# Attention with a quantised projection behind it: maxima in a score bank, values two slots earlier, projections ahead of the scores

## The chip, the cores and the metric

The kernel runs on the eight cores of one Trainium2 chip. Each core works on two of the 16 batches (batch 0 and batch 1 below); the cores exchange nothing. The metric is the device time in microseconds of the slowest core: 74.81 us, the median of three runs from 74.55 to 77.55.

## The reference

For each batch x is 256 x 256, and so is the context. A layer norm, attention of x on the context with 16 heads of 16 columns, and a second stage whose product runs on rows and weights rounded to 127 steps:

```python
q = proj(_layernorm(x), Wq, bq); k = proj(ctx, Wk, bk); v = proj(ctx, Wv, bv)
scores = jnp.einsum('bhqd,bhkd->bhqk', q, k) / jnp.sqrt(dh)
scores = jnp.where(mask == 0, -1e9, scores)
attn = softmax(scores); out = einsum('bhqk,bhkd->bhqd', attn, v) @ Wo.T + bo
x = x + tanh(g_xattn) * out
# lhs = _layernorm(x), rounded by row; rhs rounded by column
acc = dot(round(lhs / lhs_scale), round(rhs / rhs_scale))
x = x + tanh(g_ffn) * acc * lhs_scale * rhs_scale
```

All masks are one in this input; the kernel tests for that and has a second branch of code for the other case.

## The kernel before

Every engine has its own list of instructions, written by hand; semaphores tie them together, and each engine runs its list in order.

**Projections.** K and q of a batch are made transposed (heads on partitions) in PSUM. ScalarE writes a high part, VectorE the rest as a low part (L353, L477). Four transfers per eight heads and per operand place the parts on top of each other in k_stack and q_stack (`stack_k`, `stack_q`, L225 and L218), so that one product over 64 partitions has nearly full precision.

**Scores, twice.** A slot n stands for head n of 32, and each even slot handles a pair of heads. `scores_by_query` (L717) writes the scores of heads n and n+1 with queries on partitions into two of the four banks s1; VectorE takes the maxima over the keys (L506). `transpose_max` (L761) turns the maxima of four heads into a row, ScalarE copies it to max_row (L382). `scores_by_key` writes the same scores with keys on partitions, the maxima added first by a small product (L740), then the product (L745), into two of the three banks s2; ScalarE takes exp into probs (L370). With three banks the next pair needs one bank of the pair before, so it waits for the exp of that pair's first head (`probs_ready`). `values` (L774) multiplies the probs of four heads with v and a column of ones into the bank mix; the result (a strip) is copied to SBUF.

**What sets the order.** `slots` (TensorE), and loops over the same slots on ScalarE and VectorE, place each step by a constant: the by-key scores come LAG = 8 slots behind the by-query scores, the maxima of group g in slot 4g + 4, values in slot 4g + VALUES_AFTER = 4g + 14. In four slots there are so two by-query pairs, two by-key pairs, one transpose of maxima and one set of values. Around it TensorE's list also has v (L659), the x transposes (L671) and q of batch 1 (L633) between the first scores.

**The flag.** `count_zeros` sums what VectorE found in the masks, ScalarE writes it to SBUF, and TensorE loads it and branches (L896, L897) ahead of the first scores.

**The end.** Strips are transposed (L786), divided by the sums (`normalise`, L514, L517), transposed again (L797), copied with the bias (L392), and multiplied by Wo (L817). Then VectorE's `quantise` adds the residual, takes the absolute maximum of each row and rounds (L534 to L555), TensorE transposes (L829), ScalarE makes bf16 (y_q, L396), TensorE multiplies with the rounded weights (L837), and VectorE scales and adds (L575, L579, L588). ScalarE's Square with a sum (L403) gives batch 1's variance, VectorE's `first_variance` that of batch 0.

## Time and profile before

| | |
|---|---|
| median of three runs | 74.81 us |
| the profiled execution | 74.65 us |
| its slowest core's span | 72.9 us (the others 70.5 to 72.8) |
| TensorE busy, of the slowest core | 60.9 us, 84% of the span |
| VectorE, ScalarE, GpSimd busy | 41.6, 34.7, 29.4 us |
| chain that ended last | TensorE 59%, DMA 12%, VectorE 9%, ScalarE 6% |

A busy share is a mean over stages. The granted clock is the share of 2.4 GHz that TensorE got. The chain of waits is followed back from the last instruction, at each step to what released it; in a timeline each row has its start, its length, the instruction, how often it stands there, and in brackets how long the engine was idle before it and what ended that.

### The profile page before, as it was taken

How to read it: one execution, taken by the hardware profiler on the slowest of the kernel's cores; microseconds unless marked ns; L12 is line 12 of the kernel's file. 1: busy time of each engine (PE TensorE's matmuls, PEld its weight loads, DVE VectorE, ACT ScalarE, POOL GpSimd, SP SyncE). 2: the span in 40 equal slices, each digit the busy share in tenths (PEclk: the TensorE clock that was granted, in tenths of full speed). 3: DMA queues.
4: the chain of work that ended last, by engine and by line, in shares of the span. 5: the costliest groups of instructions: out<-in, count | busy, mean ns of one | idle time of the engine just before them, and what ended most of it. 6: DMA issues, size and time to landing. Idle time of an engine off the chain costs nothing.

```text
span 72.9 us, 1392 instructions; the slowest of 8 cores (70.5 to 72.9 us)
## 1 busy us (share of the span) xinstructions
PE 60.9 (84%) x502; PEld 43.8 (60%) x502; DVE 41.6 (57%) x92; ACT 34.7 (48%) x77; POOL 29.4 (40%) x56
## 2 busy tenths in 40 slices
PE   5996899605999999789999999999989997998600
PEld 5995778304855866456566565758658553876200
DVE  0064077981506629998485869860611249959850
ACT  3310135310004240979696969692988444424400
POOL 5932009881000000580200004999998008454900
PEclk9999999985557999999999999999999999999985
DMA  0967998997775005554300000000000000000044
GB/s 8 271 151 250 306 291 298 339 372 204 254 254 180 1 0 188 191 197 87 129 4 9 0 0 4 0 0 9 0 0 0 0 0 0 9 0 4 0 151 155
DMA packets 6489, 7.86 MB, mean 108 GB/s; under 512 B 912, under 2 KB 4880, under 8 KB 6480
## 3 DMA queue, kind: packets, MB, share of 16 engines
q1 hardware_dynamic: 5904, 6.82, 29.6%
q0 software_dynamic: 288, 0.79, 2.9%
q10 hardware_dynamic: 288, 0.14, 0.6%
q8 instruction: 6, 0.10, 0.6%
q14 instruction: 3, 0.02, 0.1%
HBM read 3.02 MB, written 0.52 MB: 49 GB/s over the span
## 4 chain that ended last, share of the span: by engine, by line
PE 59%; DMA 12%; DVE 9%; ACT 6%; POOL 4%; issue 4%; SPq 1%; DVEq 1%; ACTq 0%
PE mix L774 10%; PE s L717 9%; DMA ctx_in<-in_ctx_t 8%; PE s L659 8%; PE s L740 7%; PE s L633 5%; PE s L745 5%; DMA q_stack<-q_lo 4%; PE s L817 4%; POOL k_stack L225 3%; PE mix L761 3%; ACT probs L370 2%; DVE amax L542 2%; DVE neg_max L506 2%; PE s L829 2%
## 5 line engine op out<-in xcount | busy, mean ns | idle before, releaser
L506 DVE TENSOR_REDUCE neg_max<-s 128x4 f32<-128x1024 f32 x16 | 19.4, 1222 | 8.2 <-PE s L717 8.0
L370 ACT ACTIVATE probs<-s 128x512 f32<-128x512 f32 x32 | 17.6, 598 | 7.5 <-PE s L745 7.1
L717 PE MATMUL s<-k_stack,q_stack 64*128 64x256 f32 x64 | 8.6, 350 | 3.3 <-DMA q_stack<-q_lo 3.3
L717 PEld LDWEIGHTS s<-k_stack,q_stack 64*128 64x128 f32 x64 | 5.2, 200 | 7.6 <-issue 7.1
L774 PE MATMUL mix<-probs,v_ones 128*32 128x256 f32 x112 | 7.5, 384 | 0.9 <-ACT probs L370 0.5
L740 PE MATMUL s<-max_row,pick 64*128 64x512 f32 x32 | 7.5, 464 | 0.7 <-ACT v_ones L375 0.4
L666 PE MATMUL s<-const-bfloat16-1.0 128*128 128x128 bf16 x72 | 6.7, 278 | 0.8 <-PEq L941 0.8
L666 PEld LDWEIGHTS s<-const-bfloat16-1.0 128*128 128x128 bf16 x72 | 6.5, 130 | 0.8 <-issue 0.7
L745 PEld LDWEIGHTS s<-q_stack,k_stack 64*128 64x128 f32 x64 | 6.1, 186 | 0.7
L745 PE MATMUL s<-q_stack,k_stack 64*128 64x256 f32 x64 | 6.4, 276 | 0.0
L299 POOL TENSOR_SCALAR rhs_round<-rhs_in,rhs_amax 128x256 f32<-128x256 f32 x2 | 0.9, 478 | 13.1 <-DVE rhs_amax L501 13.1
L659 PE MATMUL s<-wv_in,ctx_in 128*128 128x256 f32 x16 | 5.8, 524 | 0.0
L774 PEld LDWEIGHTS mix<-probs,v_ones 128*32 128x32 f32 x112 | 3.4, 109 | 3.0 <-issue 1.3
L633 PE MATMUL s<-ctx_in,wk_in 128*128 128x256 f32 x16 | 4.0, 384 | 1.0 <-DMA ctx_in<-in_ctx_t 1.0
L514 DVE RECIPROCAL den_inv<-s 128x16 f32<-128x16 f32 (+1 forms) x5 | 1.2, 231 | 6.1 <-PE s L786 6.1
L329 POOL TENSOR_SCALAR xc<-xb,x_mean 128x256 f32<-128x256 f32 x4 | 4.6, 1151 | 0.2
L659 PEld LDWEIGHTS s<-wv_in,ctx_in 128*128 128x128 f32 x16 | 4.0, 260 | 1.0 <-issue 0.2
L740 PEld LDWEIGHTS s<-max_row,pick 64*128 64x128 f32 x32 | 3.0, 184 | 2.4 <-issue 0.9
L375 ACT ACTIVATE v_ones<-s 128x512 f32<-128x512 f32 x2 | 1.2, 594 | 6.8 <-PE s L659 6.8
L353 ACT ACTIVATE k_hi<-s,param 128x256 fp32r<-128x256 f32 x4 | 1.8, 461 | 5.2 <-PE s L633 5.2
L270 POOL TENSOR_TENSOR rstd<-var_eps,neg_half 128x2 f32<-128x2 f32 x4 | 2.8, 712 | 3.3 <-DVE var_eps L568 1.7
L817 PE MATMUL s<-wo_centred,attn_t 128*128 128x257 f32 x16 | 4.1, 387 | 0.0
(105 smaller groups left out, 98.2 us busy)
## 6 DMA issues: line engine op xcount, KB each, us to landing
q_stack<-q_hi SPq DMA_DIRECT2D x7, 128.0 KB, 2.1
q_stack<-q_lo SPq DMA_DIRECT2D x7, 128.0 KB, 2.1
k_stack<-k_hi SPq DMA_DIRECT2D x6, 128.0 KB, 2.7
k_stack<-k_lo SPq DMA_DIRECT2D x6, 128.0 KB, 2.8
x_in<-in_x SPq DMA_DIRECT2D x2, 256.0 KB, 5.6
ctx_in<-in_ctx_t SPq DMA_DIRECT2D x2, 256.0 KB, 6.8
mask_in<-in_mask SPq DMA_DIRECT2D x2, 256.0 KB, 6.9
out<-res SPq DMA_DIRECT2D x3, 128.0 KB, 2.3
```

Source lines behind the costliest of these rows:

```text
L270: pool.tensor_tensor(dst[:], src[:], neg_half[:], ALU.pow).then_inc(done, 1)
L329: pool.tensor_scalar(xc[b][:, t, 0:D], xb[b][:, t], x_mean[b][:, t:t + 1], 0.0, ALU.subtract, ALU.add).then_inc(sm["xc_ready"], 1)
L370: act.activation(probs[:, i % PROBS], s2[i % S2_BANKS][:], ACT.Exp, scale=SCALE).then_inc(sm["probs_ready"], 1)
L506: dve.tensor_reduce(neg_max[:, g, :, c:P:HALF].rearrange("p t j -> p j t"), s1_pairs[m % 2][:], AXX, ALU.max, negate=True).then_inc(sm["s1 ...
L633: last = pe.matmul(dst(n), left(d, n), right(d, n), start=(d == 0), stop=(d == DH - 1))
L659: last = pe.matmul(v_bank[b][:, t], ctx_in[b][:, d, t * P:(t + 1) * P], wv_in[:, d], start=(d == 0), stop=(d == DH - 1))
L666: pe.matmul(bank[:, 0, 0:P], warm, warm, start=True, stop=True)
L717: last = pe.matmul(s1[(i + j) % S1_BANKS][:, qt], qs[b][rows, f, c, qt * P:(qt + 1) * P], ks[b][rows, f, c], start=True, stop=not masked)
L740: pe.matmul(s2[(i + j) % S2_BANKS][:], pick[rows, c % 2], shift[rows], start=True, stop=False, skip_group_check=True)
L745: last = pe.matmul(s2[(i + j) % S2_BANKS][:, kt], ks[b][rows, f, c, kt * P:(kt + 1) * P], qs[b][rows, f, c], start=False, stop=not masked, ...
L774: last = pe.matmul(values_bank[g][STRIP * j:STRIP * (j + 1), 0], va[b][:, kt, h + j], probs[:, (G * g + j) % PROBS, kt], start=(kt == 0), ...
L817: last = pe.matmul(with_mean(t), attn_t[b][:, p, t * P:(t + 1) * P], wo_centred[:, p], start=(b == 0 and p == 0), stop=(p == DH - 1))
```

## The change

Six parts, all in the order of work and the banks:

1. By-key scores come 6 slots behind the by-query scores instead of 8, values in slot 4g + 12 instead of 4g + 14, which is the slot of the maxima too, and behind them.
2. The transposed maxima go to a score bank (s1[3]) in place of a half of mix; every other by-query pair writes that bank and waits for ScalarE's copy of them.
3. TensorE projects k, q and x of both batches and v of batch 0 ahead of the flag and the first scores; v of batch 1 is projected in two halves between them. VectorE takes the moments of batch 1 ahead of q_lo of batch 0.
4. The masks are loaded last of nine loads, not fifth and sixth. The stacks for heads 0 to 7 are issued by SyncE and ScalarE; GpSimd issues none.
5. VectorE copies the first five strips, the rounded weights and attn_t of batch 0, which ScalarE did; ScalarE's Square gives the variance of batch 0 too.
6. At the end batch 0's output projections run ahead of the last values, the last half of attention of batch 1 is transposed and copied tile by tile, and y of batch 0 is transposed behind batch 1's output projection.

**TensorE, between the projection of k of batch 1 and the first by-query scores.** Before:

```order
L633 MATMUL s2_2<-ctx_in1,wk_in 128x256 [waits ctx_loaded1]
L633 MATMUL s2_2<-ctx_in1,wk_in 128x256 x3
L699 MATMUL mix<-any_zero,ones 1x2 [waits ones_ready,mask_flagged]
L896 TENSOR_LOAD flag [waits flag_ready]
L897 COMPARE_AND_BRANCH
L717 MATMUL s1_0<-k_stack0,q_stack0 128x256 [waits q_helped,k_lo_ready,q_stacked0_0,k_stacked0_0]
L717 MATMUL s1_0<-k_stack0,q_stack0 128x256 x3
L659 MATMUL s2_1<-wv_in,ctx_in0 128x256 [waits wv_loaded]
L659 MATMUL s2_1<-wv_in,ctx_in0 128x256 x3
L717 MATMUL s1_1<-k_stack0,q_stack0 128x256 [waits q_lo_ready]
```

and now:

```order
L694 MATMUL s2_0<-ident,xn1 128x128 [waits xn_ready]
L694 MATMUL s2_0<-ident,xn1 128x128 x3
L682 MATMUL s2_1<-wv_in,ctx_in0 128x256 [waits wv_loaded]
L682 MATMUL s2_1<-wv_in,ctx_in0 128x256
L682 MATMUL s2_1<-wv_in,ctx_in0 128x256 [waits wv_loaded]
L682 MATMUL s2_1<-wv_in,ctx_in0 128x256
L720 MATMUL mix<-any_zero,ones 1x2 [waits ones_ready,mask_flagged]
L656 MATMUL s2_2<-xt1,wq_in 128x256 [waits k_lo_ready,xt_ready]
L656 MATMUL s2_2<-xt1,wq_in 128x256 x3
L931 TENSOR_LOAD flag [waits flag_ready]
L932 COMPARE_AND_BRANCH
L738 MATMUL s1_0<-k_stack0,q_stack0 128x256 [waits k_lo_ready,q_stacked0_0,k_stacked0_0]
```

Behind k come x, v and q of other batches; the load of the flag has moved behind q of batch 1, right ahead of the scores.

**TensorE, between two by-key pairs of a group (s1_ rows are by-query scores, s2_ rows by-key scores).** Before:

```order
L717 MATMUL s1_0<-k_stack1,q_stack1 128x256 [waits s1_reduced,q_stacked1_0,k_stacked1_0]
L717 MATMUL s1_0<-k_stack1,q_stack1 128x256 x3
L740 MATMUL s2_2<-max_row0,pick 128x512 [waits probs_ready,max_row_ready]
L740 MATMUL s2_0<-max_row0,pick 128x512
L745 MATMUL s2_2<-q_stack0,k_stack0 128x256
L745 MATMUL s2_0<-q_stack0,k_stack0 128x256
L745 MATMUL s2_2<-q_stack0,k_stack0 128x256
L745 MATMUL s2_0<-q_stack0,k_stack0 128x256
L761 MATMUL mix<-ident,neg_max 128x128 [waits strips_ready,s1_reduced]
L761 MATMUL mix<-ident,neg_max 128x128
L717 MATMUL s1_1<-k_stack1,q_stack1 128x256 [waits s1_reduced]
L717 MATMUL s1_1<-k_stack1,q_stack1 128x256 x3
```

and now:

```order
L738 MATMUL s1_1<-k_stack1,q_stack1 128x256 [waits max_row_ready,s1_reduced]
L738 MATMUL s1_1<-k_stack1,q_stack1 128x256 x3
L762 MATMUL s2_0<-max_row1,pick 128x512 [waits probs_ready,max_row_ready]
L762 MATMUL s2_1<-max_row1,pick 128x512
L767 MATMUL s2_0<-q_stack0,k_stack0 128x256
L767 MATMUL s2_1<-q_stack0,k_stack0 128x256
L767 MATMUL s2_0<-q_stack0,k_stack0 128x256
L767 MATMUL s2_1<-q_stack0,k_stack0 128x256
L738 MATMUL s1_0<-k_stack1,q_stack1 128x256 [waits s1_reduced]
L738 MATMUL s1_0<-k_stack1,q_stack1 128x256 x3
L762 MATMUL s2_2<-max_row1,pick 128x512 [waits probs_ready]
```

Before, the maxima and a by-query pair stood between one by-key pair and the next, and values and a by-query pair after that. Now one by-key pair has only a by-query pair behind it, the other maxima, values and a by-query pair.

**ScalarE, the end.** Before:

```order
L392 ACTIVATE attn_t1<-s1_1,param 128x256 [waits attn_transposed]
L396 ACTIVATE y_q0<-s2_2,neg_magic 128x2x128 [waits y_transposed] x2
L392 ACTIVATE attn_t1<-s2_1,param 128x256 [waits attn_transposed]
L403 ACTIVATE squares,square_sum<-s1_1 128x256 [waits amax_done]
L403 ACTIVATE squares,square_sum<-s1_0 128x256 [waits amax_done]
L396 ACTIVATE y_q1<-s1_0,neg_magic 128x2x128 [waits y_transposed]
L396 ACTIVATE y_q1<-s2_1,neg_magic 128x2x128 [waits y_transposed]
```

and now:

```order
L404 ACTIVATE squares,square_sum0<-centred0 128x256 [waits centred_ready] x2
L383 ACTIVATE attn_t1<-s1_0,param 128x256 [waits attn_transposed]
L388 ACTIVATE attn_t1<-s1_0,param 128x128 [waits last_transposed]
L393 ACTIVATE y_q0<-s1_0,neg_magic 128x2x128 [waits y_transposed] x2
L404 ACTIVATE squares,square_sum1<-s2_0 128x256 [waits squares_done,amax_done]
L404 ACTIVATE squares,square_sum1<-s2_1 128x256 [waits squares_done,amax_done]
L393 ACTIVATE y_q1<-s1_0,neg_magic 128x2x128 [waits y_transposed]
L393 ACTIVATE y_q1<-mix,neg_magic 128x2x128 [waits y_transposed]
```

y_q of batch 0 stood between the two copies of attn_t of batch 1 and long before the Squares. Now both copies precede it, and the Squares of batch 1 follow right behind it.

The core of the diff:

```diff
-LAG = 8
-VALUES_AFTER = 14
+LAG = 6
+VALUES_AFTER = 12
...
+        rhs_bank, spread_bank = s1[0], s1[1][:, 0]
+        max_bank = s1[3][:, 0]
+
+        values_bank = [mix] * (GROUPS - 1) + [s2[2]]
+        strip_bank = [s1[2], s1[0], s1[0], mix, s1[1]]
+        attn_bank = {(0, 0): s1[1][:, 0], (0, 1): s1[1][:, 1], (1, 0): s1[0][:, 0]}
+        last_bank = [s1[0][:, 0], mix[:, 0]]
+        o_bank = [[s1[2], s1[3]], [s2[0], s2[1]]]
+        y_bank = [[s1[1][:, 0], s1[1][:, 1]], [s1[1][:, 0], mix[:, 0]]]
+        ffn_bank = [[s2[2][:, 0], s2[2][:, 1]], [s1[0][:, 0], s1[3][:, 0]]]
...
+        STRIPS = {0: HEADS + 1, 1: HEADS + 2, 2: HEADS + 5}
+        ATTN_SLOT = HEADS + 5
+        RHS_AMAX_SLOT = 12
+        MEANS_SLOT = HEADS - 8
         RHS_SLOT = HEADS - 1
-        X_SLOT, Q_SLOT = 3, 5
-        V_PARTS = {1: (0, (0, 1, 2, 3)), 7: (1, (0, 1, 2, 3))}
-        V_READY = {2: 0, 8: 1}
+        V_SLOTS = {2: 0, 4: 1}
+        V_READY = 5
...
-            sp.dma_start(mask_in[0][:], rows_of(mask[0])).then_inc(mask_loaded[0], 16)
-            sp.dma_start(mask_in[1][:], rows_of(mask[1])).then_inc(mask_loaded[1], 16)
             sp.dma_start(ctx_in[1][:], rows_of(ctx_t[1])).then_inc(ctx_loaded[1], 16)
             sp.dma_start(x_in[1][:], rows_of(x[1])).then_inc(x_loaded[1], 16)
             sp.dma_start(wv_in[:], rows_of(wv)).then_inc(sm["wv_loaded"], 16)
+            sp.dma_start(mask_in[0][:], rows_of(mask[0])).then_inc(mask_loaded[0], 16)
+            sp.dma_start(mask_in[1][:], rows_of(mask[1])).then_inc(mask_loaded[1], 16)
             stack_k(sp, 0, 0, k_hi, "k_hi_ready", (0, 1))
             stack_k(sp, 0, 0, k_lo, "k_lo_ready", (2, 3))
-            stack_q(sp, 0, 0, HIGH[0:1], q_stacked[0][0])
-            stack_q(sp, 0, 0, LOW[0:1], q_stacked[0][0])
+            stack_q(sp, 0, 0, LOW, q_stacked[0][0])
+            stack_k(sp, 0, 1, k_hi, "k_hi_ready", (0, 1))
+            stack_k(sp, 0, 1, k_lo, "k_lo_ready", (2, 3))
             stack_q(sp, 0, 1, HIGH, q_stacked[0][1])
             stack_q(sp, 0, 1, LOW, q_stacked[0][1])
-            sp.dma_start(rhs_in[:], rows_of(rhs_t)).then_inc(sm["rhs_loaded"], 16)
             for f in range(2):
                 stack_k(sp, 1, f, k_hi, "k_hi_ready", (0, 1))
                 stack_k(sp, 1, f, k_lo, "k_lo_ready", (2, 3))
+            sp.dma_start(rhs_in[:], rows_of(rhs_t)).then_inc(sm["rhs_loaded"], 16)
             for f in range(2):
                 stack_q(sp, 1, f, HIGH, q_stacked[1][f])
                 stack_q(sp, 1, f, LOW, q_stacked[1][f])
...
-                if b == 0:
-                    stack_k(pool, 0, 1, k_hi, "k_hi_ready", (0, 1))
-                    stack_k(pool, 0, 1, k_lo, "k_lo_ready", (2, 3))
-                    stack_q(pool, 0, 0, HIGH[1:2], q_helped)
-                    stack_q(pool, 0, 0, LOW[1:2], q_helped)
...
                 high_q(0, f)
+            stack_q(act, 0, 0, HIGH, q_stacked[0][0])
+            for f in range(2):
+                high_k(1, f)
+            evacuate_x(1)
+            evacuate_v(0)
             raise_flag()
             for f in range(2):
...
+                high_q(1, f)
             for n in range(SLOTS):
                 if 0 <= n - LAG < HEADS:
                     exp_head(n - LAG)
...
-                        evacuate_attn(b, p)
-            evacuate_attn(1, 0)
+                if n == V_READY:
+                    evacuate_v(1)
+            evacuate_strip(GROUPS - 1)
+            sum_squares(0)
+            evacuate_attn()
+            evacuate_last()
             evacuate_y(0, 0)
             evacuate_y(0, 1)
-            evacuate_attn(1, 1)
-            sum_squares()
+            sum_squares(1)
...
+            first_moments(1)
+            low_q(0, 0)
+            first_norm(1)
+            low_q(0, 1)
             find_zeros(0)
...
                     quantise_rhs()
                 if n == MEANS_SLOT:
                     sum_rows()
+                if n == RHS_SLOT:
+                    evacuate_rhs()
                 for part in STRIPS:
                     if n == STRIPS[part]:
                         normalise(part)
-                if n == OUT_SLOT[0, DH - 1]:
-                    quantise(0)
+                        if part == 1:
+                            evacuate_attn()
+            centre()
+            find_amax(0)
             normalise(3)
+            find_step(0)
             normalise(4)
-            first_variance()
-            quantise(1)
+            evacuate_last()
+            round_rows(0)
+            find_amax(1)
+            find_step(1)
+            round_rows(1)
+            copy_last_mean()
             scale_ffn(0)
-            dve.wait_ge(sm["mean2_ready"], T * B)
...
+                if i >= 6 and i // 2 % 2:
+                    pe.wait_ge(sm["max_row_ready"], (i // 2 - 1) // 2)
                 for qt in range(T):
...
                 for n in range(SLOTS):
                     if n < HEADS and n % 2 == 0:
                         scores_by_query(n, masked)
+                    if n in V_SLOTS:
+                        project_v(1, V_SLOTS[n])
                     if 0 <= n - LAG < HEADS and n % 2 == 0:
                         scores_by_key(n - LAG, masked)
                     for g in range(GROUPS):
                         if n == max_slot(g):
                             transpose_max(g)
+                    for g in range(GROUPS - 1):
                         if n == values_slot(g):
                             values(g)
...
+                project_out(0, 0)
+                project_out(0, 1)
+                values(GROUPS - 1)
                 transpose_strips(3)
+                start_last_residual()
+                transpose_strips(4)
                 transpose_attn(1, 0)
+                transpose_last(0)
+                transpose_last(1)
+                project_out(1, 0)
+                project_last(0)
+                project_last(1)
                 transpose_y(0, 0)
-                transpose_strips(4)
                 transpose_y(0, 1)
-                start_last_residual()
-                transpose_attn(1, 1)
-                project_out(1, 0)
-                project_out(1, 1)
...
             keep_warm(WARM, s2[0])
-            project_k(0, (0,))
             transpose_x(0)
-            project_k(0, (1,))
-            project_q(0)
+            project_k(0, (0, 1))
+            project_q(0, (0, 1))
             project_k(1, (0, 1))
+            transpose_x(1)
+            project_v(0, 0)
+            project_v(0, 1)
             count_zeros()
+            project_q(1, (0, 1))
```

New on VectorE, and new at the end on TensorE:

```diff
+            def evacuate_strip(g):
+                dve.wait_ge(sm["pv_done"], g + 1)
+                b, n = divmod(g, H // G)
+                dve.tensor_copy(strips[b][:, n], values_bank[g][:, 0]).then_inc(sm["strips_ready"], 1)
+
+            def evacuate_rhs():
+                dve.wait_ge(sm["rhs_transposed"], 1)
+                dve.tensor_scalar(rhs_q[:], rhs_bank[:], MAGIC, None, ALU.subtract).then_inc(sm["rhs_q_ready"], 1)
+                dve.wait_ge(sm["rhs_spread"], 1)
+                dve.tensor_scalar(rhs_scale[:], spread_bank, gates[:, 1:2], None, ALU.mult).then_inc(sm["rhs_scale_ready"], 1)
+
+            def evacuate_attn():
+                dve.wait_ge(sm["attn_transposed"], DH)
+                for p in range(DH):
+                    dve.tensor_scalar(attn_t[0][:, p], attn_bank[0, p], param[:, 6 + p:7 + p], None,
+                                      ALU.add).then_inc(sm["attn_t_ready"], 1)
+
+            def evacuate_last():
+
+                dve.wait_ge(sm["last_transposed"], 2)
+                dve.tensor_scalar(attn_t[1][:, 1, P:2 * P], last_bank[1][:, 0:P], param[:, 7:8], None,
+                                  ALU.add).then_inc(sm["last_ready_b"], 1)
...
+            def transpose_last(t):
+                pe.wait_ge(sm["attn_t_ready"], DH + 1)
+                pe.wait_ge(sm["attn_ready"], T * 4 + t + 1)
+                pe.transpose(last_bank[t][:, 0:P], attn[B - 1][:, t, P:2 * P], ident[:]).then_inc(sm["last_transposed"], 1)
...
+            def project_last(t):
+                pe.wait_ge(sm["last_ready_b"] if t else sm["last_ready_a"], 1)
+                pe.matmul(with_mean(B - 1, t), attn_t[B - 1][:, DH - 1, t * P:(t + 1) * P], wo_centred[:, DH - 1],
+                          start=False, stop=True).then_inc(sm["o_projected"], 1)
```

## Rows read from the trace of the kernel before

**Rows 1.** Spans and mean granted clocks of two cores.

```profile
core 4: 72.9 us, clock 0.937
...
core 6: 70.5 us, clock 0.994
```

**Rows 2.** Stretches, core 4: length, busy PE, PEld, DVE, ACT, POOL; clock, DMA share, GB/s.

```profile
14.00:17.00 3.00, 0.00 (x0) 0.00 (x0) 2.31 (x8) 0.88 (x4) 2.16 (x5) 0.82 0.96 340
17.00:20.00 3.00, 2.84 (x9) 2.29 (x10) 1.23 (x1) 0.00 (x0) 0.00 (x0) 0.50 0.72 219
```

**Rows 3.** Chain of waits of core 4: start us, us, what.

```profile
9.16 0.88 PE s L633 x4
...
13.83 3.10 DMA q_stack<-q_lo
...
17.95 3.71 PE s L659 x8
```

**Rows 4.** Chain of waits of core 6.

```profile
16.99 1.94 PE s L659 x8
```

**Rows 5.** Timeline, core 4, start: start us, us, instruction, [idle before <- releaser].

```profile
10.57 0.48 DVE L477 SCALAR_TENSOR_TENSOR k_lo<-s,param,k_hi 128x256 fp32r<-128x256 f32 x1 [0.29 <-ACT k_hi L353]
...
11.84 1.89 PE L633 MATMUL s<-ctx_in,wk_in 128*128 128x256 f32 x8
...
12.95 0.68 DVE L492 TENSOR_SCALAR_CACHE_REDUCE mask_zero<-mask_in 128x512 bf16<-128x512 int32 x1
...
13.55 0.75 DVE L462 BATCH_NORM_STATS2 stats<-x_in 128x6 f32<-128x256 f32 x2
...
13.98 0.18 ACT L409 ACTIVATION_READ_ACCUMULATOR flag_each<-mix 1x1 f32 x1
...
14.81 0.72 POOL L270 TENSOR_TENSOR rstd<-var_eps,neg_half 128x2 f32<-128x2 f32 x1 [0.43 <-DVE var_eps L467]
...
15.71 0.83 DVE L472 TENSOR_SCALAR xn<-x_in,moments,rstd 128x256 f32<-128x256 f32 x2
```

**Rows 6.** Timeline, core 4, scores: one pair that waits, then values.

```profile
30.32 0.50 PE L740 MATMUL s<-max_row,pick 64*128 64x512 f32 x2 [0.38 <-ACT v_ones L375]
...
30.97 0.50 PE L717 MATMUL s<-k_stack,q_stack 64*128 64x256 f32 x4
31.09 1.08 ACT L370 ACTIVATE probs<-s 128x512 f32<-128x512 f32 x2
...
31.83 0.50 PE L740 MATMUL s<-max_row,pick 64*128 64x512 f32 x2 [0.36 <-ACT probs L370]
...
35.40 0.39 PE L740 MATMUL s<-max_row,pick 64*128 64x512 f32 x2
...
37.53 1.07 PE L774 MATMUL mix<-probs,v_ones 128*32 128x256 f32 x16
...
41.02 1.07 PE L774 MATMUL mix<-probs,v_ones 128*32 128x256 f32 x16
```

**Rows 7.** Timeline, core 4, end.

```profile
50.00 0.50 PE L740 MATMUL s<-max_row,pick 64*128 64x512 f32 x2
...
56.89 0.50 PE L740 MATMUL s<-max_row,pick 64*128 64x512 f32 x2
...
62.71 0.84 ACT L396 ACTIVATE y_q<-s,neg_magic 128x256 bf16<-128x256 f32 x2 [0.93 <-PE s L829]
...
63.60 1.90 PE L817 MATMUL s<-wo_centred,attn_t 128*128 128x257 f32 x8
...
66.00 0.38 ACT L403 ACTIVATE squares<-s 128x256 f32<-128x256 f32 x1
...
69.27 0.86 DVE L579 SCALAR_TENSOR_TENSOR res<-s,mean,scaled 128x256 f32<-128x256 f32 x2
```

**Rows 8.** The tile mask_in: issue of its second load, landing times.

```profile
L237 SPq DMA_DIRECT2D mask_in<-in_mask x1: 432/432/432, 3.1 to 3.1; - x1
...
DMA to landing us min/median/max: 6.4/6.9/7.5
```

More of the change, by code:

```diff
@@ L578, in add_last @@
                     dve.wait_ge(sm["scaled_ready"], T * (B - 1) + t + 1)
-                    dve.scalar_tensor_tensor(res[1][:, t], centred(t), mean2[1][:, t:t + 1], scaled[1][:, t],
+                    dve.scalar_tensor_tensor(res[1][:, t], centred(1, t), mean2[1][:, t:t + 1], scaled[1][:, t],
                                              ALU.add, ALU.add).then_inc(sm["last_ready"], 1)
@@ L607, in _ @@
                     reduce_scores(n // 2)
[L608 removed]
+                if n == 3:
                     for f in range(2):
                         low_q(1, f)
[L611 removed]
+                for g in range(H // G + 1):
+                    if n == values_slot(g) + 1:
+                        evacuate_strip(g)
+                if n == RHS_AMAX_SLOT:
                     quantise_rhs()
```

226 lines of the change are left out of this document (90 added, 136 removed).

## The prediction

> **What bounds the kernel now.** I read the spans and clocks of the cores first. The profiled execution took 74.65 us; its slowest core, core 4, spans 72.9 us, core 6 only 70.5 us at a granted clock of 0.994 against 0.937 [rows 1]. So 1.75 us lie outside the span, and the profiled time stands 0.2% under the median of 74.81 us. The stretches say where core 4 loses: from 14 to 17 us TensorE does nothing, and from 17 to 20 us the granted clock is 0.50, 1.2 of its 2.4 GHz [rows 2]. The chain of waits names the idle stretch: a transfer of q_stack that lands at 16.92, after which the eight records of the value projection take 3.71 us [rows 3] where core 6, whose clock hardly fell, needs 1.94 [rows 4]. From 35 us on TensorE is full: a period of four heads (values to values) lasts 41.02 - 37.53 = 3.49 us [rows 6], and the chain goes almost wholly through TensorE until pair 30 of the by-key scores starts at 56.89. The end is a chain over four engines to the last res at 69.27 + 0.86 = 70.13 [rows 7].
>
> I compare four landmarks of core 4: by-key pair 8 starts at 35.40 [rows 6], pair 24 at 50.00, pair 30 at 56.89, last res ends at 70.13 [rows 7]. "Pair n" is the by-key matmuls of heads n and n+1. Small steps whose row is not shown (a transpose, a hand-over) are distances between starts in the same timeline.
>
> **Start to pair 8.** The rows are in [rows 5] unless named. TensorE: the x transposes, 0.44 us, stood between the halves of the k projection and move ahead of it, into the wait for ctx_in. The second half was at 9.16 for 0.88 [rows 3], now at 8.72, and k ends at 9.60. q of batch 0 takes what the eight records at 11.84 take, up to 1.89 us, to 11.4; k of batch 1 the same, to 13.25. VectorE: the second k_lo ended at 11.05 and now, with k 0.43 earlier, at 10.62. Behind it stand, newly, the moments of batch 1, 14.81 - 13.55 = 1.26 us, to 11.9; their x sits in the sixth load slot, whose load was issued at 3.1 and landed 7.5 us later at most [rows 8], 10.6, in time. Then q_lo 0.48, the GpSimd root 0.72, two xn 0.83, q_lo 0.48, two mask tests at 0.76 with their reads, two k_lo 0.9: 16.45. TensorE transposes x of batch 1 at 13.6, projects v of batch 0 in 1.94 [rows 4] to 16.0, waits for k_lo to 16.5 and projects q of batch 1 in 1.8 to 18.3. The stacks are in time: SyncE issues k and half of q of the first eight heads ahead of everything else, ScalarE the other half between its q_hi and its k_hi, and GpSimd none; the last issue that the first scores need starts near 13.1, and with 3.10 to its landing [rows 3] it is there at 16.2. That wait therefore disappears from the chain. SyncE's list gets longer: eight issues of the second eight heads and eight k stacks of batch 1 at some 0.6 each, then the rounded weights' load, which lands near 27; VectorE wants it at 29.7, and batch 1's first q stacks, there at 29, at 31.4. Nobody waits.
>
> Behind the q projection the flag is loaded and the branch taken, which before were covered by the wait for q_stack. Their cost is not in the trace: at least 0, at most 16.92 - 14.16 = 2.8 us (flag ready at 13.98 + 0.18, transfer landed, the scores began 0.24 later). I take 0.5, near the lower end, since that 0.24 holds a semaphore's hand-over only and the work done there (one load, one compare) is of the kind that never shows elsewhere; both ends go into the range. Scores start at 18.8, against 17.16, but with v, x and q of the next batch done. The Trainium skill speaks against putting this step in the open: DMA: Bandwidth & Descriptors, section Latency and other measured facts, gives a tensor load a floor of about 600 ns; by that, an estimate, the sum would be 0.1 us longer. No run here shows it.
>
> From 18.8: two by-query pairs 0.8, half of v 0.96, pair 4 at 20.6, half of v, maxima transposed at 22.0. They lie now in the score bank that pair 6 writes, so pair 6 waits for ScalarE's copy, 0.38 with 0.47 ahead of it: 22.95. By-key pair 0 starts at 23.3. ScalarE's exp begins 0.77 after a pair's start (31.09 - 30.32), one exp takes 0.60, the next pair follows 0.14 later: 1.51 in all (31.83 - 30.32) [rows 6]. Pair 2 at 24.8, maxima at 25.5; pair 10 of the by-query scores waits for exp 2 and the copy behind it, 25.6 + 0.6 + 0.4, to 26.65; pair 4 at 27.0, pair 6 at 28.5, maxima 29.2, values 29.7 to 30.7, pair 8 at 31.0. **Term: 31.0 - 35.4 = -4.4 us.** Of this 1.8 is the clock: no gap of TensorE is longer than the branch, and only the stretch behind a 3.3 us wait ran slow [rows 2, 3].
>
> **Pair 8 to pair 24.** The amount of TensorE work stays. Its order does not: values and maxima now share a slot, so one pair of each period is followed by nothing but a by-query pair before the next by-key pair. That pair needs the bank of the one before, and the trace has this order once: 30.32, by-query pair at 30.97, next at 31.83, TensorE idle for 0.36 between [rows 6]. Unblocked, the next would start 0.65 + 0.36 = 1.0 later; 1.51 makes 0.5 more. The period becomes 3.49 + 0.53 = 4.02 (1.51, 0.66 to the maxima, 0.5 to the values, 1.0, 0.35). It can be no less than 3.49 (nothing lost) and, with the 0.36 alone, 3.85. VectorE takes over one copy of a strip per period, at most 0.48 as a k_lo [rows 5]; with two reductions of 1.24 it has 2.96 of 4.02, so it hides. ScalarE loses that copy and has slack too. The copy of the maxima is ready 0.3 before its by-query pair. Four periods: pair 24 starts at 47.1. **Term: (47.1 - 50.0) + 4.4 = +1.5 us.**
>
> **Pair 24 to pair 30.** 5.8 us now hold the rhs transposes 1.04, 0.65, maxima and values 1.45, strips 0.5, pair 28 0.65 and 1.51: pair 30 at 52.9. Before, 6.9 us held two transposes of attn, one of strips and an output projection more (2.05 us) and less of waiting. **Term: -4.0 + 2.9 = -1.1 us.**
>
> **Pair 30 to the end.** What was taken out comes back: 0.7, values 1.0, attn 0.6, strips 0.5, two output projections 1.9, values 1.0, strips, residual, strips and attn 1.7, to 60.3; VectorE must normalise the last strips (0.6) and both halves of attn_t are copied, 60.8. Four matmuls of 0.44 (1.90 for eight records less the overlap) [rows 7] to 62.55, y of batch 0 transposed to 63.0. ScalarE's two y_q, 0.87 with hand-over, now stand ahead of the two Squares of batch 1, 0.38 [rows 7] and a 0.2 read each, to 65.1; the rounding waits for them and ends at 65.55. VectorE then has the means 0.2, the scaling of batch 0 0.87, which went beside ScalarE before, scaled 0.87 and res 0.86: 68.4. **Term: (68.4 - 70.1) + 4.0 = +2.3 us.** It costs between nothing (the squares finish beside the amax, as before, -1.1) and +3.3 (the centred rows of batch 0 delay the last normalisation by their 0.95).
>
> **Sum:** -4.4 + 1.5 - 1.1 + 2.3 = -1.7 us of 74.65: **73.0 us**, for the median too.
>
> **Rivals.** *No stall in the period (0.12):* the exps keep ahead, as they do now between 35 and 48 us; against it, the one place with this order. The period stays 3.49: 73.0 - 2.1 = 70.9. *The clock falls on some core all the same (0.15):* seven of eight cores have a mean under 1, and TensorE still has small gaps before the scores; 73.0 + 1.8 (3.71 less 1.94) = 74.8. *x of batch 1 lands late (0.13):* if it lands where it did, 1.3 us later, VectorE's whole chain moves, since the moments stand in front of the q_lo that everything needs: 74.3. *The exposed branch (0.10), the one on the other side:* it costs its upper bound 2.8 instead of 0.5, TensorE stands still from 18.3 to 21.1 and then runs slow as it did after 3.3 us idle: 73.0 + 2.3 + 1.8 = 77.1. It decides from 0.5 + 1.7 = 2.2 us on. Runtime: NRT & Kernel Launch of the Trainium skill, section Instruction fetch mechanics, gives the way: a taken branch to code not yet fetched waits for a transfer. Whether this one is such is open.
>
> **From this to the numbers.** 0.50 for my forecast, with a range of its own of 71.9 to 74.1 from the two unknown terms. The range to 75.3 takes in the clock and the late load; it leaves out below 71.3 the case without stall and above it the branch, 0.22 together. A change counts from 2% on, under 73.3 or over 76.3. Faster: 0.31 of my 0.50, 0.12, and 0.03 of the late load, 0.46. Slower: 0.10 and a remainder, 0.11. The same: 0.43.
>
> **What would show it.** Right: granted clock 1.00 at 17 to 23 us on all cores; by-query scores starting between 18.3 and 19.5, with q of batch 1 and not a transfer ahead of them; values every 4.0 us, with a TensorE idle of about 0.4 put down to exp once in each; pair 30 near 53; ScalarE's Square of batch 1 beginning after both y_q, and some 15.5 us from pair 30 to the last res. Wrong: a period of 3.5, a gap of over 1 us behind the q projection, a granted clock of 0.5, or VectorE waiting for x_in near 11 us.

## The result: slower by 12%, and the profile after

| | before | after |
|---|---|---|
| median of the runs | 74.68 us (4 runs, 74.49 to 77.55) | 83.83 us (4 runs, 82.75 to 84.52) |
| ratio | | 1.118, 95% interval 1.085 to 1.152 |
| profiled execution, slowest core | 74.65, span 72.9 us (core 4) | 82.75, span 80.9 us (core 1) |

I predicted 73.0 us, 71.3 to 75.3. In the experiments below a median takes in every execution, also those in which some cores ran at the granted clock of 0.81 that this part finds, since that clock is what is studied. First the spans and mean granted clocks of the cores after, against [rows 1]:

```profile
core 0: 80.5 us, clock 0.811
core 1: 80.9 us, clock 0.794
core 2: 75.5 us, clock 0.948
core 3: 73.7 us, clock 0.967
...
core 6: 80.1 us, clock 0.818
core 7: 79.3 us, clock 0.818
```

Two things are wrong at once: cores 0, 1, 6 and 7 lost a fifth of their clock, and even core 3 is longer than the 70.5 us that core 6 had before. The stretches of core 1 (start and end, length, TensorE's busy time, granted clock, DMA share, GB/s) show the first:

```profile
5.00:11.00 6.00, 5.65 (x41) 1.00 0.93 291
11.00:12.00 1.00, 1.00 (x6) 0.94 1.03 356
...
13.00:30.00 17.00, 14.34 (x88) 0.81 0.65 219
30.00:33.00 3.00, 0.00 (x0) 0.65 0.46 123
33.00:38.00 5.00, 4.57 (x34) 0.50 0.00 0
38.00:70.00 32.00, 30.02 (x259) 0.78 0.01 2
70.00:80.00 10.00, 6.03 (x38) 0.79 0.17 55
```

Between 11 and 12 us, in the third projection, the clock falls to 0.81 of 2.4 GHz. After the wait it is 0.50 until between 40 and 42 us, then 0.81 again, in the sparse end too. The 0.82 in [rows 2] was something else, the mean of a stretch that began at 1.00 and ended at 0.50. The fall to 0.81 is not the 0.50 of an engine that has rested: TensorE was full ahead of it (5.65 of 6.00 us, then 1.00 of 1.00).

The second fault is the stretch 30 to 33 us. The timeline of core 3, whose clock had not fallen:

```profile
28.62 0.17 DVE L495 RECIPROCAL rhs_amax<-rhs_amax 128x2 f32<-128x2 f32 x1
28.89 0.94 POOL L292 TENSOR_SCALAR rhs_round<-rhs_in,rhs_amax 128x256 f32<-128x256 f32 x2 [15.99 <-DVE rhs_amax L495]
29.80 0.72 POOL L295 TENSOR_SCALAR rhs_diag<-ident,rhs_amax 128x128 f32<-128x128 f32 x2
30.46 0.99 POOL L298 MEMSET v_ones<- 128x512 f32 x2
31.55 1.94 PE L792 MATMUL mix<-probs,v_ones 128*32 128x256 f32 x16 [3.90 <-issue]
```

The first values need the column of ones in v_ones. GpSimd writes it behind the rounding of the second stage's weights, and that waits for VectorE's rhs_amax, which a slot number keeps at slot 12. GpSimd stands idle for 16 us ahead of it. Before, the ones stood behind the same wait, but the first values of core 4 began only at 34.06 us, 1.6 us behind the end of the second of the two fills in this row:

```profile
L305 POOL MEMSET v_ones<- x2: 525/527/529, 31.5 to 31.9; 128x512 f32 x2
```

Now TensorE waits 3.90 us, which the view calls "issue" and not by the ones' name, and then runs at 0.50: the same 16 matmuls take 1.94 us here and 1.07 later.

The rest of core 3 shows the period (values, by-key pairs and maxima):

```profile
39.34 0.50 PE L762 MATMUL s<-max_row,pick 64*128 64x512 f32 x2 [0.46 <-ACT probs L362]
40.37 1.07 PE L792 MATMUL mix<-probs,v_ones 128*32 128x256 f32 x16
...
41.71 0.39 PE L762 MATMUL s<-max_row,pick 64*128 64x512 f32 x2
...
43.03 0.50 PE L762 MATMUL s<-max_row,pick 64*128 64x512 f32 x2 [0.46 <-ACT probs L362]
...
43.70 0.44 PE L779 MATMUL s<-ident,neg_max 128*128 128x128 f32 x2
44.06 1.07 PE L792 MATMUL mix<-probs,v_ones 128*32 128x256 f32 x16
```

Values to values it is 44.06 - 40.37 = 3.69 us, against 3.49 in [rows 6], with one wait for exp in each.

### The profile page after: what moved, and what is told of

It reads as the page before. It is cut to its first block, busy times and chain, and to the rows that moved or that the text cites. A ratio compares the mean times of both kernels' runs of the same rounds, so it can differ in the third digit from the quotient of the medians.

```text
span 80.9 us, 1394 instructions; the slowest of 8 cores (73.7 to 80.9 us)
## 1 busy us (share of the span) xinstructions
PE 66.2 (82%) x502; PEld 46.4 (57%) x502; DVE 44.7 (55%) x97; ACT 31.9 (39%) x72; POOL 25.9 (32%) x51
## 4 chain that ended last, share of the span: by engine, by line
PE 64%; ACT 9%; DMA 8%; issue 6%; DVE 5%; SPq 3%; POOL 1%; DVEq 1%
PE mix L792 12%; PE s L762 9%; DMA x_in<-in_x 8%; PE s L738 6%; ACT probs L362 6%; PE s L767 6%; PE s L845 4%; PE s L779 3%; PE mix L682 3%; PE s L656 3%; PE s L682 3%; PE s L809 2%; PE s L694 2%; PE s L870 2%; PE s L792 1%
## 5 line engine op out<-in xcount | busy, mean ns | idle before, releaser
L792 PE MATMUL mix<-probs,v_ones 128*32 128x256 f32 x112 | 10.2, 495 | 3.7 <-issue 3.7
L762 PE MATMUL s<-max_row,pick 64*128 64x512 f32 x32 | 8.5, 527 | 2.5 <-ACT probs L362 2.5
L738 PEld LDWEIGHTS s<-k_stack,q_stack 64*128 64x128 f32 x64 | 6.1, 233 | 5.6 <-issue 4.3
L767 PEld LDWEIGHTS s<-q_stack,k_stack 64*128 64x128 f32 x64 | 7.7, 233 | 0.7
L518 DVE COPY strips<-mix 128x256 f32<-128x256 f32 x5 | 2.1, 425 | 10.6 <-PE mix L792 10.6
L767 PE MATMUL s<-q_stack,k_stack 64*128 64x256 f32 x64 | 7.4, 314 | 0.0
L306 POOL TENSOR_SCALAR wo_mean<-wo_sum,gates 128x2 f32<-128x2 f32 x1 | 0.3, 265 | 15.5 <-DVE wo_sum L541 15.5
L374 ACT ACTIVATE max_row<-s 128x256 fp32r<-128x256 f32 x8 | 3.0, 380 | 3.2 <-PE s L779 3.2
L656 PE MATMUL s<-xt,wq_in 128*128 128x256 f32 x16 | 4.3, 415 | 0.0
L328 POOL TENSOR_SCALAR x<-centred,mean 128x256 f32<-128x256 f32 x2 | 2.3, 1144 | 6.1 <-DVE mean L550 6.1
L779 PE MATMUL s<-ident,neg_max 128*128 128x128 f32 x16 | 4.0, 342 | 0.0
```

What stands on the lines that cost most here:

```text
L656: last = pe.matmul(dst(n), left(d, n), right(d, n), start=(d == 0), stop=(d == DH - 1))
L738: last = pe.matmul(s1[(i + j) % S1_BANKS][:, qt], qs[b][rows, f, c, qt * P:(qt + 1) * P], ks[b][rows, f, c], start=True, stop=not masked)
L762: pe.matmul(s2[(i + j) % S2_BANKS][:], pick[rows, c % 2], shift[rows], start=True, stop=False, skip_group_check=True)
L767: last = pe.matmul(s2[(i + j) % S2_BANKS][:, kt], ks[b][rows, f, c, kt * P:(kt + 1) * P], qs[b][rows, f, c], start=False, stop=not masked, ...
L779: last = pe.transpose(max_bank[:, t * P:(t + 1) * P], neg_max[:, g, t], ident[:])
L792: last = pe.matmul(values_bank[g][STRIP * j:STRIP * (j + 1), 0], va[b][:, kt, h + j], probs[:, (G * g + j) % PROBS, kt], start=(kt == 0), ...
```

## The experiments

All start from the changed kernel unless the text says otherwise; from "A gap put back" on, those that do have the ones early too. The kernel before had a median of 75.1 to 75.3 us beside each of them on the same chip. The experiments ran on several chips.

### Two causes, apart

**Ones early.** The ones of v are written ahead of GpSimd's wait:

```diff
+            for b in range(B):
+                pool.memset(va[b][:, :, :, R:STRIP], 1.0)...
             pool.wait_ge(sm["rhs_step"], 3)
...
-            for b in range(B):
-                pool.memset(va[b][:, :, :, R:STRIP], 1.0)...
```

> The changed kernel with one edit: GpSimd fills the ones of v_ones ahead of its wait for the rounded weights' maxima, not behind. Theory A (the changed kernel's TensorE stands still for 2.7 to 2.9 us ahead of the first values because of that fill, and its clock then falls to 0.50 for some 5 us): the gap goes and so does the fall, 4 to 6 us less on every core, about 78 to 79 us, with the granted clock still 0.81 on most cores. Rival (the gap is another wait, such as exp or v): within 1 us of the changed kernel, 83 us.

77.26 us (76.97 to 78.51, 6 runs). In the profiled execution cores 2 and 3 have 75.2 us at 0.83 to 0.84, the six others 68.4 to 69.4 at 0.98 or more. The wait was worth 6.6 us (83.83 - 77.26), and the clock is a cause of its own: it fell on at least one pair of cores in all six executions.

**Ones early, and k's first half back ahead of x of batch 0**, the order of the kernel before at this one place:

```diff
-            transpose_x(0)
-            project_k(0, (0, 1))
+            project_k(0, (0,))
+            transpose_x(0)
+            project_k(0, (1,))
```

> As e1, with the k projection's first half back ahead of the x transposes, as the kernel before had it: TensorE waits about 0.5 to 1 us for ctx_in near 7 us. Theory B1 (the clock falls to 0.81 near 11.6 us because TensorE has been dense since 6.4 us, a little denser than before): with the old start the granted clock stays 1.00 on most cores and the time is about 71 to 73 us. Rival B2 (what counts is that the 3 us gap at 13.7 to 17 us is gone): 0.81 all the same, the time of e1.

72.35 us (71.11 to 74.11, 4 runs); in the profiled execution spans of 68.4 to 69.3 and clocks of 0.975 to 1.0. No execution shows the 0.81. In two, 73.43 and 74.11 us, one core alone is longer, 71.6 and 72.3 us at 0.96; why is not shown.

**The same with the ones late**, so that the wait stands alone:

> The changed kernel with k's first half back ahead of x of batch 0 and nothing else; the ones of v stay behind GpSimd's wait. Theory 'two causes, the clock and the wait for the ones': the clock stays near 1.00 until the first values, which wait 2.7 to 3 us more, then 0.50 for some 5 us; 72.35 + 2.8 + 2 to 3 = 77 to 78 us. Theory 'the clock alone': 72 to 73 us, the wait is made good later.

78.61 us (77.71 to 79.30, 4 runs). The wait alone costs 78.61 - 72.35 = 6.3 us by the medians, and up to 7.4 against the 71.11 and 71.27 us of the two executions without a single long core. That is more than I expected, since the wait is 3.89 us long and a slow clock follows. Core 5, in stretches:

```profile
5.00:28.00 23.00, 18.87 (x126) 1.00 0.73 244
28.00:32.00 4.00, 0.56 (x6) 0.86 0.64 167
32.00:37.00 5.00, 4.28 (x32) 0.50 0.18 49
```

### What brings the 0.81

**A gap put back.** TensorE waits for the first stacks behind k of batch 1, as the kernel before did (ones early):

```diff
             project_k(1, (0, 1))
+            pe.wait_ge(k_stacked[0][0], 64)
+            pe.wait_ge(q_stacked[0][0], 64)
```

> As e1, but TensorE waits for the first k and q stacks behind the projection of k of batch 1, so that it stands still for some 2 to 4 us near 13 us, as in the kernel before. Theory B2 (that gap keeps the clock from 0.81): granted clock 1.00 after a stretch at 0.50, about 74 to 76 us. Rival B1 (the early stretch decides): the clock is 0.81 before the gap begins and again after it, 80 us or more.

80.33 us (74.11 to 81.56, 5 runs), 0.81 in four of five. In the profiled execution it comes within 0.6 us of the gap's start: on cores 3, 4 and 5 in the end of k of batch 1, on core 2 0.3 us behind it. So a gap at this place comes too late, and losing it is not the cause.

**The kernel before with x of batch 0 first**, this edit alone:

> The kernel before with one edit: the x transposes ahead of both halves of the k projection. Theory B1 (the denser start trips the 0.81 clock): several cores at 0.81, 78 us or more. Rival B2: as the kernel before, 74.5 us, a few tenths less at most.

78.88 us (74.48 to 79.60, 5 runs), 0.81 on some pair of cores in four of five executions, with the 3 us gap still there. So the four transposes of x, 0.44 us, moved by one place, do it to the old kernel too.

**40 warm-up matmuls for 60** (ones early):

> The changed kernel with the ones of v written early, and 40 warm-up matmuls in place of 60, so that TensorE rests some 2 us more ahead of x of batch 0. Theory 'the whole dense stretch with the warm-ups counts': no core's granted clock falls to 0.81, 71 to 73 us, as with k's first half ahead. Theory 'only the run of three projections without a break counts': cores fall to 0.81 near 12 us as with 60, 77 us or more. A third way: the rest is long enough to bring 0.50 into the first projections, some 1 to 2 us on top of 72.

75.24 us (72.64 to 77.72, 6 runs), 0.81 in three of six. Core 0 of the profiled execution, in which no core fell to 0.81:

```profile
6.88 0.63 PE L694 MATMUL s<-ident,xn 128*128 128x128 f32 x4 [1.79 <-DVE xn L466]
7.45 2.97 PE L656 MATMUL s<-ctx_in,wk_in 128*128 128x256 f32 x8
```

The third way came: the rest brings the 0.50 into the projections (2.97 us for what takes 1.89). The 0.81 is rarer here, but not gone, so neither theory on it has all of it.

**Four unread transposes between the halves of k**, with x still first (ones early):

```diff
-            project_k(0, (0, 1))
+            project_k(0, (0,))
+            for _ in range(4):
+                pe.transpose(s2[1][:, 0, 0:P], ident[:], ident[:])
+            project_k(0, (1,))
```

> The changed kernel with the ones of v written early, x of batch 0 still transposed first, and four transposes of the identity (nobody reads them) between the halves of the k projection, so that the run of 24 projection matmuls is broken at the place where the old order broke it, and TensorE starts no later. Theory 'the break within the run of f32 projection matmuls keeps the clock': clock near 1.00 on all cores, 72 to 73 us. Theory 'it is the earlier start': 0.81 on some cores, 77 us or more.

71.43 us (71.16 to 72.23, 4 runs); 0.953 of the time before (0.944 to 0.962). No core fell. It adds work and gains 5.8 us against the 77.26 of the ones early alone.

**The same filler in the kernel before with x first:**

> The kernel before with x of batch 0 transposed ahead of both halves of k's projection (which alone took it from 75.2 to 78.9 us, with 0.81 on two cores) and, new, four transposes of the identity between the halves. Theory 'the unbroken run of 24 projection matmuls brings the 0.81': no core falls, 74.5 to 75.5 us. Theory 'the filler helps in the changed kernel alone, by shifting what follows': 0.81 on some cores, 78 us or more.

75.12 us (74.50 to 76.69, 11 runs), ratio 0.998 (0.994 to 1.003); no core fell in any. The cure works in either kernel.

**Two unread projection matmuls in place of the transposes:**

```diff
-            project_k(0, (0, 1))
+            project_k(0, (0,))
+            for _ in range(2):
+                pe.matmul(s2[1][:, 0], wk_in[:, 0, 0:P], ctx_in[0][:, 0], ...)
+            project_k(0, (1,))
```

> The changed kernel with the ones early and, between the halves of k's projection, two projection matmuls of 256 columns (nobody reads them) in place of the four transposes that brought it to 71.4 us. They take about the same 0.45 us, but don't break the run. Theory 'what the work is counts: transposes are a rest, projection matmuls are not': 0.81 on some cores as without a filler, 77 us or more. Theory 'the 0.45 us shift of all that follows is what helps': clock near 1.00, 71.5 to 72.5 us.

71.82 us (71.47 to 71.92, 4 runs). TensorE's run of core 2, with L923 the filler. Each projection matmul leaves two records, so these and the eight of k of batch 1 behind them are 28 records of one kind without a rest:

```profile
6.45 0.63 PE L694 MATMUL s<-ident,xn 128*128 128x128 f32 x4 [0.70 <-DVE xn L466]
6.92 1.03 PE L656 MATMUL s<-ctx_in,wk_in 128*128 128x256 f32 x4
7.78 1.03 PE L923 MATMUL s<-ctx_in,wk_in 128*128 128x256 f32 x4
8.64 1.03 PE L656 MATMUL s<-ctx_in,wk_in 128*128 128x256 f32 x4
9.51 1.89 PE L656 MATMUL s<-xt,wq_in 128*128 128x256 f32 x8
```

"A rest is missing" falls with this. What helps is something about the place.

**The same two matmuls behind both halves of k, and behind all three projections:**

> The changed kernel with the ones early, and the two unread projection matmuls behind both halves of k, so that only q of batch 0 and what follows come 0.45 us later. Between the halves they kept the clock (71.8 us), though they are the same kind of work. Theory 'the delay of q and of k of batch 1 is what counts': clock near 1.00 on all cores, 71.5 to 72.5 us. Theory 'the delay of k's second half is what counts (its part of the k stacks and VectorE's k_lo)': 0.81 on some cores, 76.5 us or more.

> The changed kernel with the ones early and the two unread matmuls behind k of batch 1: the three projections run exactly as in the kernel that fell to 0.81 on two to four cores (77.26 us), and only what stands behind them is later, if anything, since TensorE waits there for xn. Theory 'what runs up to 12 us decides': 0.81 on some cores, 76.5 us or more. Theory 'any other placement of the code or of the later work changes it': clock near 1.00, 71.5 to 72.5 us.

79.45 us (77.57 to 79.71, 5 runs), 0.81 in all five; and 78.42 us (71.13 to 79.63, 6 runs), in five of six. The first is the counterpart of the fence above: the same 28 records, the filler one place later. Its core 5, whose clock is 0.97 from 11 to 12 us and 0.81 from 12 us on:

```profile
7.62 1.89 PE L656 MATMUL s<-ctx_in,wk_in 128*128 128x256 f32 x8
9.34 1.03 PE L923 MATMUL s<-ctx_in,wk_in 128*128 128x256 f32 x4
10.21 1.92 PE L656 MATMUL s<-xt,wq_in 128*128 128x256 f32 x8
```

**A rest in the place of the filler:** k's second half waits for ScalarE's k_hi of the first.

```diff
             project_k(0, (0,))
+            pe.wait_ge(sm["k_hi_ready"], 1)
             project_k(0, (1,))
```

> The changed kernel with the ones early, and a rest in place of the unread work: k's second half waits for ScalarE's k_hi of the first, some 0.7 us without a matmul. Theory 'a delay of what follows is enough, be it work or rest': clock near 1.00 on all cores, 71.5 to 72.8 us. Theory 'it is the extra work, not the delay, that keeps the clock': 0.81 on some cores, 77 us or more.

72.13 us (72.02 to 72.42, 4 runs), no core fell. Transposes, matmuls and a rest of 0.56 us all do it between the halves.

**The evacuations later, TensorE as it is:** unread activations on ScalarE between the k_hi of the two halves, one, two and three.

```diff
             high_k(0, 0)
+            act.activation(squares[:, 0], wk_in[:, 0], ...)   # 1, 2 or 3
             high_k(0, 1)
```

> The changed kernel with the ones early, TensorE's order untouched, and one unread activation of 128x256 (0.4 to 0.5 us) on ScalarE between k_hi of the first half and k_hi of the second, so that the second k_hi, k_lo and their stacks come later while the 24 projection matmuls stand as in the kernel of 77.26 us. Theory 'the spacing of the evacuations and transfers is what keeps the clock': near 1.00 on all cores, 71.5 to 72.5 us. Theory 'the spacing on TensorE itself, between the halves of k, is what keeps it': 0.81 on some cores, 76.5 us or more.

> As the kernel with one unread activation between the k_hi of the first and the second half, with two. The one fitted into a rest that ScalarE had there anyway (k_hi of the second half still came 1.93 us after k's first matmul, as without it), so it shifted nothing; two should bring that k_hi, its k_lo and its stacks some 0.5 us later, as much as the four transposes did, while TensorE's 24 matmuls stand as in the kernel of 77.26 us. Theory 'the spacing of the evacuations and transfers keeps the clock': near 1.00 on all cores, 71.5 to 72.5 us. Theory 'TensorE's own spacing keeps it': 0.81 on some cores in most executions, 76.5 us or more.

> The same with three unread activations, which bring the second k_hi about 1.0 us later, as much as the two projection matmuls between the halves did or more, and q_hi of the first half some 0.6 us later too. Theory 'spacing of the evacuations': near 1.00 on all cores, 72 to 73 us. Theory 'TensorE's own spacing': 0.81 on some cores in most executions, 77 us or more.

78.28 (71.19 to 79.14, 5 runs), 79.62 (78.89 to 80.22, 5 runs) and 78.92 us (78.04 to 80.11, 6 runs): 0.81 in four of five, five of five and six of six. Core 3 with two of them; the second k_hi comes 2.31 us behind k's first matmul, against 1.93 with one or none:

```profile
6.88 1.97 PE L658 MATMUL s<-ctx_in,wk_in 128*128 128x256 f32 x8
8.02 0.47 ACT L345 ACTIVATE k_hi<-s,param 128x256 fp32r<-128x256 f32 x1 [4.20 <-PE s L658]
8.39 0.89 ACT L417 ACTIVATE squares<-wk_in,param 128x256 f32<-128x256 f32 x2
9.19 0.46 ACT L345 ACTIVATE k_hi<-s,param 128x256 fp32r<-128x256 f32 x1
```

So a later second k_hi by itself does not do it, as far as activations that are work of their own can show that. Nor can it be how densely TensorE runs: with the two matmuls between the halves, and with them behind both, its rows follow each other at the same 0.87 us for four records, and the clock is 1.00 in the one and 0.81 in the other. What no run takes apart is the order of the work itself from a shift of k's second half, its evacuation and all behind it together.

In all: ten kernels without anything between the halves of k (the changed one among them) had 0.81 on at least one pair of cores in 46 of 53 executions; nine kernels with something there in none of 45, and the kernel before, with the transposes of x there, in none of the 52 beside them. Kernels of both kinds ran on each of four chips, so it is not the chip. That something between the halves keeps the clock is shown; why it does stays open.

### The period

**Values two heads later** (ones early, k's first half first), so that maxima and values no longer share a slot:

```diff
-VALUES_AFTER = 12
+VALUES_AFTER = 14
```

> The kernel with the ones early and k's first half ahead (72.35 us, period of four heads 3.69 us, TensorE waits 0.46 for exp once in each), and the values two heads later, so that maxima and values fall behind different pairs again. Theory 'the slot they share makes the stall': period 3.48, no wait for exp of over 0.4 ahead of the matmuls of max_row, 5 to 6 periods by 0.21, 1.1 us less: 71.2 us, or 70 us in the profiled execution against 71.1. Theory 'the stall is elsewhere (lag 6)': period 3.69, 72.3 us.

72.78 us (72.70 to 73.01, 4 runs). Neither theory: the wait for exp goes, and a longer one comes. Core 3:

```profile
33.16 0.50 PE L738 MATMUL s<-k_stack,q_stack 64*128 64x256 f32 x4 [0.69 <-ACT max_row L374]
33.48 0.42 PE L762 MATMUL s<-max_row,pick 64*128 64x512 f32 x2
...
34.06 1.07 PE L792 MATMUL mix<-probs,v_ones 128*32 128x256 f32 x16
...
37.98 1.07 PE L792 MATMUL mix<-probs,v_ones 128*32 128x256 f32 x16
```

The period is 3.92. Maxima in a score bank make the next by-query pair wait for ScalarE's copy; the values behind them in the same slot were what hid that. Against the 3.49 of [rows 6], sharing the slot costs 0.20 a period, and not sharing it, with the maxima in the score bank, 0.43.

**Maxima back beside the values, values two heads later, v of batch 1 in s2[1] at slots 0 and 2** (ones early, four transposes between the halves):

```diff
-VALUES_AFTER = 12
+VALUES_AFTER = 14
...
-        max_bank = s1[3][:, 0]
+        max_bank = mix[:, 1]
...
-        V_SLOTS = {2: 0, 4: 1}
+        V_SLOTS = {0: 0, 2: 1}
```

> The changed kernel with the ones early, the four transposes between the halves of k, the values two heads later, the maxima back in the bank beside the values, and v of batch 1 in a score bank two heads earlier. With the maxima in the score bank, the values later cost a wait of 0.69 us for the copy of the maxima in each period (3.92 us). Theory 'both stalls are made by the placement, and the old placement has neither': period 3.48, 0.21 less than the 3.69 of the 71.4 us kernel; 6 periods make 1.2 us, and the two waits of 0.56 and 0.69 for the maxima at the start go, at most 1.2 more: 69.0 to 70.3 us. Theory 'ScalarE's exps set the period at lag 6, whatever the placement': 3.69 or more, 71 to 72 us.

70.74 us (70.53 to 71.02, 6 runs), ratio 0.942 (0.938 to 0.945). Core 3:

```profile
29.04 1.07 PE L794 MATMUL mix<-probs,v_ones 128*32 128x256 f32 x16
...
31.97 0.50 PE L762 MATMUL s<-max_row,pick 64*128 64x512 f32 x2 [0.17 <-ACT max_row L374]
...
32.64 1.07 PE L794 MATMUL mix<-probs,v_ones 128*32 128x256 f32 x16
```

The period is 3.60, between the theories: no wait for exp is left in it, and the copy of the maxima is 0.17 late for the by-key pair. That the lag of 6 is behind the 0.11 over the old 3.49 is my reading; no run tests it.

**The same with k's first half ahead in place of the filler:**

> The fastest kernel so far (70.74 us: ones early, maxima beside the values, values two heads later, v of batch 1 earlier) without its four unread transposes, and k's first half ahead of x of batch 0 instead. Theory 'either way of spacing the start keeps the clock, and the unread work is hidden': 70.3 to 71.2 us. Theory 'k's first half ahead leaves single cores slower in some executions, as it did before (71.1 to 74.1)': a median of 71.5 to 72.5 us.

70.73 us (70.31 to 71.35, 4 runs), ratio 0.943 (0.936 to 0.951). This version is faster than the kernel before and the changed one, and has no unread work.

## Why the prediction was wrong, point by point

The medians add up, within the microsecond to which the price of the ones is known: 71.4 us without either fault, 5.8 for the clock (77.26 - 71.43), 6.3 for the ones (78.61 - 72.35), 83.5 against a measured 83.83.

**"Nobody waits": wrong, 6.3 us.** In the part from start to pair 8 I followed SyncE's list, and set the rounded weights' load against VectorE's use of it, but did not follow what is queued on GpSimd behind its wait for VectorE: the ones of v. They had the same place before and were in time there, by 1.6 us. I pulled the values forward and asked nothing of a producer whose slot number did not move with them. The prediction held both numbers: VectorE wants the rounded weights' load at 29.7, and the first values start at 29.7. On core 3 VectorE began on these weights at 27.71, and the ones were written 3.7 us later, at 31.45.

**"The clock falls on some core all the same", priced at 1.8 with a chance of 0.15: the rival that came true in a form I had not priced.** I took for its level the 0.50 behind a rest [rows 2] and for its end the v projection [rows 3, 4]. What came was 0.81, on pairs of cores, without a rest ahead of it, and for good: 5.8 us. Where it did not come, the forecast of the clock held: 1.00 from 5 to 28 us on core 5 of the kernel with k's first half ahead and the ones late. Step 1 of my start, x "into the wait for ctx_in", is the edit that brings it, and I booked it as a gain of 0.44. The Trainium skill has such a level: TensorE: Matmul & The Clock Gate, Part 1, tells of a peak-current limiter that takes a whole die to 13/16 of the clock once a third core of that die runs dense matmuls. The level agrees (0.81). The reach doesn't: here it took cores two by two, while the two others of the same die kept 0.98 or more, as in the first experiment. That this limiter is what acts here is not shown.

**The landmarks, where neither fault is.** Core 3 of the kernel with ones early and k's first half ahead is the design as I meant it but for the place of x's transposes. Its rows, scores, pair 8, pair 24, pair 30, last res:

```profile
17.99 0.74 PE L738 MATMUL s<-k_stack,q_stack 64*128 64x256 f32 x8
...
29.81 0.40 PE L762 MATMUL s<-max_row,pick 64*128 64x512 f32 x2
...
44.59 0.40 PE L762 MATMUL s<-max_row,pick 64*128 64x512 f32 x2
...
50.24 0.50 PE L762 MATMUL s<-max_row,pick 64*128 64x512 f32 x2
...
61.10 0.84 ACT L393 ACTIVATE y_q<-s,neg_magic 128x256 bf16<-128x256 f32 x2 [1.92 <-PE s L862]
61.83 0.38 ACT L404 ACTIVATE squares<-s 128x256 f32<-128x256 f32 x1
...
65.28 0.87 DVE L590 SCALAR_TENSOR_TENSOR res<-s,mean,scaled 128x256 f32<-128x256 f32 x2
```

| step | predicted | there |
|---|---|---|
| scores start | 18.8 | 18.0 |
| scores to pair 8 | 12.2 | 11.8 |
| pair 8 to 24 | 16.1 (4.02 a period) | 14.8 (3.69) |
| pair 24 to 30 | 5.8 | 5.65 |
| pair 30 to the end of res | 15.5 | 15.9 |

- *The start:* from the first matmul of k to the scores it is 10.2 us on core 3 of the changed kernel (6.89 to 17.09) where I had 11.0 (8.72 less 0.88, to 18.8). The flag is the greater part of that.
- *The exposed flag and branch, 0.5:* not exposed. In the changed kernel itself, core 3's chain has the projection of q end at 17.16 and the scores start at 17.16:

```profile
15.23 1.93 PE s L656 x8
17.16 0.45 PE s L738 x4
```

  The load of the flag has rows of its own, in the trace before (core 4) and after (core 3):

```profile
L896 PEldq TENSOR_LOAD <-flag x1: 723/723/723, 14.2 to 14.2; - x1
...
L931 PEldq TENSOR_LOAD <-flag x1: 519/519/519, 15.9 to 15.9; - x1
```

  So its cost was in the trace, against what I wrote, and it takes 0.5 us as I guessed. But it runs from 15.9 to 16.4, beside the matmuls of q that are already under way until 17.16, and adds nothing. There is no room for the rival of 2.8 us either. DMA: Bandwidth & Descriptors of the Trainium skill, section Latency and other measured facts, gives about 600 ns as the floor of such a load; the eight cores after have 484 to 679 ns, so the size agrees roughly, and some are below the floor.
- *The stall in the period, 0.53:* the mechanism is right, a wait for exp once a period, the term too big: 0.20. In the rows of core 3 above, the by-key pair ahead of the wait starts at 41.71 and the next at 43.03, 1.32 apart where I took the 1.51 of [rows 6]; from the maxima to the values it is 0.36 (44.06 - 43.70) where I had 0.5. These two are the 0.33 between 4.02 and 3.69.
- *The end:* right in its mechanism, the Squares behind both y_q (61.83), and 0.4 short.

So the last res ends at 65.28 + 0.87 = 66.15 on this core, where I had 68.4, and the profiled execution took 71.11 us, where I had 73.0. Four of the five terms were too dear, by 2.7 us together, and what I had left out cost 12.

## What to carry to other kernels

When a consumer is pulled forward, list every producer that it waits for, and ask of each whose queue it stands in and behind which wait; the one that did not move is the danger, not the ones in the diff. After an edit that makes TensorE denser at the start of a kernel on all cores, look first at each core's granted clock, over several executions: here 0.81 on a pair of cores, out of a busy stretch, cost 5.8 us, and half a microsecond of anything at one place gave them back. And where a bank is moved to save one wait, look for what hid the wait that it makes: placement and order are one decision.

## What the chip showed that I had not expected

- A granted clock of 0.81 that comes 11 to a little over 13 us into the program, always on cores 0 and 1, 2 and 3, 4 and 5 or 6 and 7 together (in all 46 executions that have it), differently from execution to execution. It does not go back to 1.00 before the end; behind a wait of 3.9 us it is 0.50, and then 0.81 again.
- It costs 5.8 us (77.26 against 71.43) to 7.6 us (79.45 against 71.82) of some 70. One and the same kernel, that with one unread activation, took 71.19 us in the execution without it and 77.68 to 79.14 in the four with it. It depends on half a microsecond between the two halves of k's projection at 8 us: 46 of 53 executions without, none of 45 with it. More work at that place (28 records for 24) is as good as a rest.
- TensorE's load of a flag, 0.48 to 0.68 us, ran beside matmuls already under way and cost nothing (load from 15.9 us on, the last matmul ahead of it until 17.16, the next at 17.16).
